# Gate scan of a gated cross-attention layer: one product and one transpose in place of four products, the guard computed by tokens

### What is the reference?

```python
log_f = log_sigmoid(fg); F = cumsum(log_f)          # over tokens
log_D[s, t] = F[s] - F[t] + ig[t]   for t <= s      # else -inf
max_log_D[s] = max_t log_D[s, t]
D = exp(log_D - max_log_D)
C = (q k^T / sqrt(dh)) * D
normalizer = maximum(abs(C.sum(-1)), exp(-max_log_D))
h = (C / (normalizer + EPS)) @ v
```

### What was edited?

Only -F by tokens is still a product. `acol` is formed from it ahead of the residual of step 6, beside a copy of -F into `gt[:, 1, :]`; TensorE turns `acol` to get a by heads, behind the first `y` products of step 7. The products for a and for F by heads are gone, with `tri`, `FM` and `em`. M itself is turned after the first scores in step 2; VectorE subtracts it from -F (`emx`) at the start of step 3, and ScalarE exponentiates `emx` into `emt` in step 2, after the last decay tiles. The log-sigmoid (`gt[:, 3, :]`) is computed ahead of `scaled(m, 1)` instead of behind it.

```diff
 # ScalarE
                     if i == 0:
                         if ok(u_):
                             gelu(u_, NS - 1, True)
-                        if ok(m):
-                            if past(m - 1):
-                                act.wait_ge(em_p.sem, em_p.at(m - 1, 1))
-                            act.wait_ge(mx_d.sem, mx_d.at(m, 4))
-                            act.activation(em[:, :], FM[:, :], ACT.Exp, scale=-1.0).then_inc(em_a.sem, 1)
                         if ok(u_):
                             hi(u_, NS - 1)
                         if ok(m):
                             decays(m, ((0, range(8)), (1, range(8)), (2, range(4))))
...
                     if i == 3 and ok(m):
                         c_high(m, 0)
-                        act.wait_ge(em_p.sem, em_p.at(m, 1))
-                        ...
-                        act.activation(emt[:, :], G[:, 480:512], ACT.Copy).then_inc(em_s.sem, 1)
...
                     if i == 2 and ok(m):
                         decays(m, ((3, range(8)),))
+                        act.wait_ge(em_d.sem, em_d.at(m, 1))
+                        ...
+                        act.activation(emt[:, :], emx[:, :], ACT.Exp).then_inc(em_s.sem, 1)
 # VectorE
+                    if i == 3 and ok(m):
+                        dve.wait_ge(em_p.sem, em_p.at(m, 1))
+                        ...
+                        tt(emx[:, :], gt[:, 1, :], G[:, 480:512], ALU.subtract).then_inc(em_d.sem, 1)
...
                     if i == 7 and ok(p):
-                        dve.wait_ge(lf_p.sem, lf_p.at(p, 1))
+                        dve.wait_ge(lf_p.sem, lf_p.at(p, 2))
                         dve.tensor_copy(aT[:, :], G[0:HB, 64:192]).then_inc(mx_d.sem, 1)
                         ...
                         dve.tensor_tensor_scan(MT[:, :], aT[:, :], aT[:, :], -3.0e38, ALU.max, ALU.max)
-                        ...
-                        tt(FM[:, :], G[0:HB, 192:320], MT[:, :], ALU.add).then_inc(mx_d.sem, 1)
-                        ...
-                        tt(acol[:, :], G[:, 320:352], gb[:, 0:HB], ALU.add).then_inc(mx_d.sem, 1)
...
+                    if i == 6 and ok(p):
+                        dve.wait_ge(gat_e.sem, gat_e.at(p, 2))
+                        stt(gt[:, 3, :], gb[:, HB:], 0.0, gt[:, 2, :], ALU.min, ALU.subtract).then_inc(lf_d.sem, 1)
                     if i == 6 and ok(m):
                         scaled(m, 1)
                     if i == 6 and ok(p):
-                        dve.wait_ge(gat_e.sem, gat_e.at(p, 2))
-                        stt(gt[:, 3, :], gb[:, HB:], 0.0, gt[:, 2, :], ALU.min, ALU.subtract).then_inc(lf_d.sem, 1)
+                        dve.wait_ge(lf_p.sem, lf_p.at(p, 1))
+                        ...
+                        tt(acol[:, :], G[:, 320:352], gb[:, 0:HB], ALU.add).then_inc(mx_d.sem, 1)
+                        dve.tensor_copy(gt[:, 1, :], G[:, 320:352]).then_inc(mx_d.sem, 1)
                     if i == 6 and ok(m):
                         residual(m, 1)
 # TensorE
+            def turn(q):
+                pe.wait_ge(mx_d.sem, mx_d.at(q, 2))
+                apart(pe, q, passed)
+                pe.transpose(G[0:HB, 64:192], acol[:, :], ident[:, :]).then_inc(lf_p.sem, 1)
 # second(n, i, q): the second sweep over (k, b)
                         lora2(i, k, b, 0, 0)
+                        if k == 0 and b == 0 and q is not None:
+                            turn(q)
 # body
-                    if i == 3 and ok(m):
-                        pe.wait_ge(em_a.sem, em_a.at(m, 1))
-                        apart(pe, m, passed)
-                        pe.transpose(G[:, 480:512], em[:, :], ident[0:HB, 0:HB]).then_inc(em_p.sem, 1)
...
                         if i == 2 and ok(m):
                             scores(m, 0, t)
+                            pe.wait_ge(mx_d.sem, mx_d.at(m, 4))
+                            apart(pe, m, passed)
+                            pe.transpose(G[:, 480:512], MT[:, :], ident[0:HB, 0:HB]).then_inc(em_p.sem, 1)
                         if i == 7 and ok(p):
                             pe.wait_ge(lf_d.sem, lf_d.at(p, 1))
-                            lf = gt[:, 3, :]
-                            mm(G[:, 320:352], ntri[:, :], lf, True, True)
-                            mm(G[0:HB, 64:192], gb[:, 0:HB], ident[:, :], True)
-                            mm(G[0:HB, 64:192], lf, ntri[:, :], False, True)
-                            mm(G[0:HB, 192:320], lf, tri[:, :], True, True).then_inc(lf_p.sem, 1)
+                            mm(G[:, 320:352], ntri[:, :], gt[:, 3, :], True, True).then_inc(lf_p.sem, 1)
                         if ok(t):
-                            second(t, i - 2)
+                            second(t, i - 2, p if i == 7 and ok(p) else None)
```

More of the change, by code:

```diff
@@ L94, in flamingo_kernel @@
         identh = sb("identh", [P, P], F16)
-        tri = sb("tri", [P, P])
         ntri = sb("ntri", [P, P])
@@ L112, in flamingo_kernel @@
         MT = sb("MT", [HB, P])
-        FM = sb("FM", [HB, P])
-        em = sb("em", [HB, P])
+        emx = sb("emx", [P, HB])
         emt = sb("emt", [P, HB])
@@ L173, in flamingo_kernel @@
         qt_p, qt_h, qt_l = cnt("qt_p", 2), cnt("qt_h", 2), cnt("qt_l", 2)
-        gat_p, gat_s, gat_e, lf_d, lf_p = cnt("gat_p", 1), cnt("gat_s", 2), cnt("gat_e", 2), cnt("lf_d", 1), cnt("lf_p", 1)
+        gat_p, gat_s, gat_e, lf_d, lf_p = cnt("gat_p", 1), cnt("gat_s", 2), cnt("gat_e", 2), cnt("lf_d", 1), cnt("lf_p", 2)
         mx_d = cnt("mx_d", 4)
-        em_a, em_p, em_s = cnt("em_a", 1), cnt("em_p", 1), cnt("em_s", 1)
+        em_d, em_p, em_s = cnt("em_d", 1), cnt("em_p", 1), cnt("em_s", 1)
         dec_a, dec_g = cnt("dec_a", 4), cnt("dec_g", 4)
@@ L276, in spread_m @@
             def spread_m(n):
-                sp.wait_ge(mx_d.sem, mx_d.at(n, 3))
+                sp.wait_ge(mx_d.sem, mx_d.at(n, 4))
                 if past(n - 1):
@@ L348, in body @@
                 if isinstance(t, int) and t == -2:
-                    for tile, v in ((ident, 0.0), (tri, 1.0), (ntri, -1.0), (mhalf, -0.5), (euler, 2.718281828459045)):
+                    for tile, v in ((ident, 0.0), (ntri, -1.0), (mhalf, -0.5), (euler, 2.718281828459045)):
                         pool.memset(tile[:, :], v).then_inc(c_pool.sem, 1)
@@ L354, in body @@
                         pool.memset(rev[:, :, e:e + 1], float(NE - e)).then_inc(c_pool.sem, 1)
-                    pool.wait_ge(c_pool.sem, 7 + NE)
+                    pool.wait_ge(c_pool.sem, 6 + NE)
                     pool.affine_select(out=ident[:, :], in_=ident[:, :], compare_op=ALU.not_equal, fill=1.0, base=0,
                                        pattern=[[-1, P]], channel_multiplier=1).then_inc(c_pool.sem, 1)
[L358 to L361, removed]
+                    pool.affine_select(out=ntri[:, :], in_=ntri[:, :], compare_op=ALU.is_ge, fill=0.0, base=0,
+                                       pattern=[[1, P]], channel_multiplier=-1).then_inc(c_pool.sem, 1)
+                    pool.wait_ge(c_pool.sem, 8 + NE)
                     pool.tensor_copy(identh[:, :], ident[:, :]).then_inc(c_pool.sem, 1)
@@ L525, in body @@
                         c_high(m, 0)
-                        act.wait_ge(em_p.sem, em_p.at(m, 1))
-                        if past(m - 1):
-                            act.wait_ge(po_d[1].sem, po_d[1].at(m - 1, 2))
-                        act.activation(emt[:, :], G[:, 480:512], ACT.Copy).then_inc(em_s.sem, 1)
                     if i == 0 and ok(t):
@@ L563, in body @@
                         decays(m, ((3, range(8)),))
+                        act.wait_ge(em_d.sem, em_d.at(m, 1))
+                        if past(m - 1):
+                            act.wait_ge(po_d[1].sem, po_d[1].at(m - 1, 2))
+                        act.activation(emt[:, :], emx[:, :], ACT.Exp).then_inc(em_s.sem, 1)
                     if i == 6 and ok(p):
@@ L768, in body @@
                                 .then_inc(xo_d.sem, 1)
+                    if i == 3 and ok(m):
+                        dve.wait_ge(em_p.sem, em_p.at(m, 1))
+                        if past(m - 1):
+                            dve.wait_ge(em_s.sem, em_s.at(m - 1, 1))
+                        tt(emx[:, :], gt[:, 1, :], G[:, 480:512], ALU.subtract).then_inc(em_d.sem, 1)
                     if i in (3, 4) and ok(m):
@@ L785, in body @@
                     if i == 7 and ok(p):
-                        dve.wait_ge(lf_p.sem, lf_p.at(p, 1))
+                        dve.wait_ge(lf_p.sem, lf_p.at(p, 2))
                         dve.tensor_copy(aT[:, :], G[0:HB, 64:192]).then_inc(mx_d.sem, 1)
-                        dve.wait_ge(mx_d.sem, mx_d.at(p, 1))
+                        dve.wait_ge(mx_d.sem, mx_d.at(p, 3))
                         if past(p - 1):
@@ L793, in body @@
                             .then_inc(mx_d.sem, 1)
-                        dve.wait_ge(mx_d.sem, mx_d.at(p, 2))
-                        if past(p - 1):
-                            dve.wait_ge(em_a.sem, em_a.at(p - 1, 1))
```

(36 more changed lines are left out.)

### What did one profiled run look like?

How to read it: one execution, slowest core, us unless ns; L and a number is a source line. 1 busy time by engine, 2 the same in 40 slices (tenths; PEclk the granted TensorE clock), 3 DMA queues, 4 the chain that set the end, 5 groups by cost and what they waited for, 6 DMA issues and landing times.

```text
span 1215.2 us, 33234 instructions
## 1 busy us (share of the span) xinstructions
PE 1102.7 (91%) x12496; PEld 812.1 (67%) x12496; DVE 1000.1 (82%) x2018; ACT 817.4 (67%) x1816; POOL 315.7 (26%) x231
## 2 busy tenths in 40 slices
PE   2239999999999999999999999999999999999997
PEld 1137777777776777767676776767677676767764
DVE  4786988889798888979888897979889797978754
ACT  4558586677768676775867677586767758677442
POOL 2332232312233231323323132332313233221200
PEclk9999999999999999999999999999999999999999
DMA  6831040312003031310303121030303003020000
GB/s 242 282 112 63 20 140 19 122 35 104 35 22 134 17 121 35 104 35 25 130 17 121 35 104 35 29 127 17 121 35 104 35 30 125 0 88 19 1 19 18
DMA packets 42774, 87.41 MB, mean 72 GB/s; under 512 B 6257, under 2 KB 15089, under 8 KB 42097
## 3 DMA queue, kind: packets, MB, share of 16 engines
q1 hardware_dynamic: 42736, 86.91, 20.8%
HBM read 78.25 MB, written 8.65 MB: 72 GB/s over the span
## 4 chain that ended last, share of the span: by engine, by line
DVE 35%; PE 25%; ACT 19%; issue 15%; DMA 2%; POOL 1%; DVEq 1%; SPq 0%; ACTq 0%; POOLq 0%
PE hid L901 14%; PE y L901 6%; ACT hid L426 5%; DVE hid L594 4%; ACT decay L468 4%; DVE hid L596 4%; DVE C_l L626 3%; ACT gv_h L448 3%; DVE Ct L618 3%; DVE gv_l L606 3%; ACT C_h L480 2%; DVE gv_l L603 2%; DVE x L668 2%; DVE uc L660 2%; DVE st L649 2%
## 5 line engine op out<-in xcount | busy, mean ns | idle before, releaser
L901 PE MATMUL hid<-xT_h,w_h 128*128 128x256 f16 x1024 | 280.4, 274 | 2.6 <-ACT hid L426 0.9
L901 PE MATMUL hid<-xT_h,w_l 128*128 128x256 f16 x1024 | 280.1, 274 | 0.0
L901 PE MATMUL hid<-xT_l,w_h 128*128 128x256 f16 x1024 | 280.1, 274 | 0.0
L426 ACT ACTIVATE hid<-hid,b1s 128x256 f32<-128x256 f32 x512 | 205.9, 475 | 64.5 <-DVE gv_l L606 39.6
L901 PE MATMUL y<-w_l,gv_h 128*128 128x512 f16 x512 | 194.0, 379 | 0.0
L901 PE MATMUL y<-w_h,gv_h 128*128 128x512 f16 x512 | 194.0, 379 | 0.0
L901 PE MATMUL u_lora<-a,gv_h 128*128 128x128 f16 x1024 | 150.6, 220 | 28.1 <-ACT gv_h L448 17.2
L446 ACT ACTIVATE gv_h<-hid 128x512 f16<-128x512 f32 x128 | 80.2, 626 | 131.9 <-DVE hid L594 131.8
L468 ACT ACTIVATE decay<-decay,acol 128x128 f32<-128x128 f32 x512 | 154.3, 387 | 5.9 <-DMA decay<-mscr 5.7
L901 PE MATMUL y<-w_h,gv_l 128*128 128x512 f16 x512 | 149.2, 380 | 0.0
L406 POOL TENSOR_TENSOR st<-st,mhalf 128x16 f32<-128x16 f32 x32 | 102.4, 3199 | 164.1 <-DVE st L651 164.1
(11 more groups left out here) (187 smaller groups left out, 2430.8 us busy)
## 6 DMA issues: line engine op xcount, KB each, us to landing
decay<-mscr SPq DMA_DIRECT2D x64, 512.0 KB, 5.4
xin<-in_x SPq DMA_DIRECT2D x16, 512.0 KB, 3.5
kin<-in_ctx_T SPq DMA_DIRECT2D x16, 512.0 KB, 8.8
vin<-in_ctx_tok SPq DMA_DIRECT2D x16, 512.0 KB, 3.4
xres<-in_x SPq DMA_DIRECT2D x16, 512.0 KB, 8.2
out<-xoo SPq DMA_DIRECT2D x16, 512.0 KB, 2.8
hid<-in_w1t SPq DMA_DIRECT2D x2, 1024.0 KB, 9.4
xoo<-in_w2t SPq DMA_DIRECT2D x2, 1024.0 KB, 9.6
```

Of the source, the lines that this page charges most:

```text
L426: act.activation(hid[:, int(second), i % 2, k * T:(k + 1) * T], H[i % 2][:, k * T:(k + 1) * T], ACT.Gelu_apprx_tanh, bias=b1s[:, 2 * i + k ...
L901: return pe.matmul(out_, l, r, start=start, stop=stop, skip_group_check=True)
```

### How long did it take before?

| | |
|---|---|
| median of 3 runs | 1215.77 us (1215.56 to 1215.94) |
| profiled execution: time, span | 1216.9 us, 1215.2 us |
| granted TensorE clock, mean | 0.998 of full speed |
| PE busy | 1102.7 us (91%) |
| DVE busy | 1000.1 us (82%) |
| ACT busy | 817.4 us (67%) |
| POOL busy | 315.7 us (26%) |
| chain that ended last | DVE 35%, PE 25%, ACT 19%, issue 15% |

### What was expected?

In the changed stretch TensorE waits; VectorE's residual, then ScalarE, set the pace. Earlier VectorE work 0.3, late load 0.85 and new Exp 0.2 us sum to 1.35 us in 14 to 15 rounds: likeliest 1233 us, range 1219 to 1241.

### What happened to the run time?

New time over old: 1.0106, so slower.

The changed kernel takes 1228.57 us (1227.74 to 1230.64, 4 runs) against 1215.86 us (1215.56 to 1216.46): 12.7 us more, ratio 1.0106, 95% interval 1.0093 to 1.0119.

What follows compares the result with a forecast made beforehand.

Steps and rivals of the forecast that it cites:

- the likeliest case: Whole kernel: 1.35 us more in some 14 to 15 rounds, 19 to 20 us, a little taken off: 1233 us.
- the side forecast: Whole kernel: slower than the kernel before, chance 0.83; faster had 0.08, within 0.2% 0.09.
- strongest counter-case: Table load early, VectorE slack: TensorE saves about 0.4 us wait, 0.4 us products a round; 1203 us; faster 0.08.

### Why the prediction held, and where its reasons fell short

The measured 1228.57 us lies in the range (1219 to 1241), 4.4 us under the likeliest case (1233), and on the side forecast.

The main cause of the measured 12.7 us is the place of ScalarE's table load for Exp. The Exp of `em` used to be the first of the round and pulled the 1.28 us load into idle time. Without it the load comes directly ahead of the decays, behind two copies, so the decays start 1.02 us later, ScalarE's copy `zs` behind them 0.78 us later, and TensorE waits for `zs` (9.4 us in 14 rounds; 0.7 us, once, before). Moving only `em` with its load behind the copies in the kernel before took that kernel from 1215.79 to 1229.73 us. With the load put back early in the changed kernel, rounds at the full clock fell from 71.69 to 70.95 us; with TensorE's work put back as well, the time was 1219.31 us, against 1216.29 of the kernel before beside it. So the load is 0.74 us of the 0.92 us a round; the rest is VectorE's 0.20 us, with 0.12 us more and 0.13 us less elsewhere.

Point by point:

- Forecast: the load moves behind the copies, the decays start 1.0 us later, and all but ScalarE's slack of 0.16 us, so 0.85 us, comes through. Right. Measured 1.02 and 0.78, net 0.74. ScalarE's slack was the 0.16 us of idle time at `zs`, and a little more in the tail of the decays.
- Forecast: `acol` and a copy move ahead of VectorE's residual, onto the chain, 0.3 us. Right in kind, too large. Back-to-back small operations start 0.1 us apart here, so their durations (0.19 and 0.18 us) must not be added; it cost 0.20 us between the gate input and the normalised values. That order alone made the kernel before 1218.57 us (ratio 1.0018); and with the early load and TensorE's work both put back into the changed kernel, its rounds stay 0.20 us above the 70.76 us of the kernel before.
- Forecast: the new Exp into `emt` delays the Gelu table load behind it, 0.2 us. Too large. Step 2 grew by 0.12 us (from the Exp load to the Gelu load 6.09 against 5.97 us), and 0.13 us came back by the next step 6. The likeliest case was high by this term and the one above: 1.35 us a round forecast, 0.92 measured.
- Forecast: what TensorE saves mostly lengthens its later wait. Right as the change stands. With three products of the removed sizes put back into the changed kernel the round stayed at 71.69 us.
- That claim stopped short, though. Idle time on TensorE is not always free. With the table load early and the work still gone, TensorE waited 0.42, 0.61 and 1.04 us within 3.6 us, and in seven rounds the granted clock fell to half (1.2 GHz) for about 3 us (in the round read closely, within the last of these waits); the steady ones of those rounds took 72.42 to 72.59 us instead of 70.95, and the kernel 1226.37 us. With the work put back the first of these waits went, the second shrank to 0.39 us, and the clock held: 1219.31 us.
- The prediction's strongest counter-case, an early load with slack on VectorE and 0.8 us of TensorE's saving counting in each round (1203 us), is not borne out: with the load early, even the rounds at the full clock took 70.95 us, no less than the 70.76 of the kernel before.

The second cost was not foreseen, and that it hardly shows in the changed kernel is luck. TensorE has nearly the same three waits there (0.42, 0.60 and 1.04 us), but a lowered clock shows in one round only. That round took 72.53 us, 0.84 more than its neighbours and not 1.5, probably because part of the loss falls into the wait for `zs`, which is there anyway. Why the clock falls in every second round with the early load and in hardly any with the late one was not settled.

| median us | TensorE's products gone | products put back |
|---|---|---|
| table load late | 1228.57 (the change) | 1229.89 |
| table load early | 1226.37 | 1219.31 |

### What carries over to other kernels?

The first activation of another table set carries the table load with it: before moving or deleting it, see what the load was hiding under, and ask for the load explicitly at that place. Work removed from an engine that then waits for another was worth nothing here, and on TensorE it can cost: it lengthened short waits that lay close together, and the granted clock fell in the last of them. An undo that brings the time back only in part may have uncovered a second cost: compare round lengths and the granted clock before dropping the theory.

### What was not expected of the hardware?

- A table switch costs 1.28 us and nothing more here: the load starts 0.02 us after the copy ahead of it ends (657.38 + 0.63, 658.03), and the decays start 0.01 us after it (658.03 + 1.28, 659.32). The Trainium skill, "ScalarE: Activation LUTs", section "What ACT_TABLE_LOAD costs", adds a drain of about 1.38 us to the load, some 2.66 us for a switch; no load in these traces shows it. The Trainium skill, "ScalarE: Activation LUTs", section "Step-by-step: what each stage is for", says that the load is put right before the activation that needs the new table; the trace agrees, with the load directly between the copies and the decays.
- With the table load early and the products gone, TensorE's clock fell in alternate rounds of equal work: 0.50 for 653 to 656 us, having fallen in the last of waits of 0.42, 0.61 and 1.04 us, and 1.00 after waits of 0.39 and 1.04 us with the removed work put back. Three float32 products that nobody reads made the kernel with the early load 7 us faster.
